# Depthwise convolution's image and taps in nine transfers, its last channel steps reordered, and the centring moved

**Profiler page.** The page is one execution under the profiler, slowest core; times in us unless marked ns, Lnnn a source line. Parts: engine busy times, 40 slices in busy tenths (PEclk is TensorE's granted clock), DMA queues, the critical chain, the costliest instruction groups (busy, mean ns, idle before and its releaser), DMA issues. The chain is left out here.

```text
span 1126.7 us, 21540 instructions
## 1 busy us (share of the span) xinstructions
PE 923.6 (82%) x7150; PEld 753.8 (67%) x7152; DVE 774.3 (69%) x1991; ACT 631.2 (56%) x1438; POOL 296.4 (26%) x371
## 2 busy tenths in 40 slices
PE   4599999783564879999808798989999668999998
PEld 4477888663453879999706576676666446777785
DVE  6465766786566844444337879778788747889997
ACT  0154444353433045555416768868687557888885
POOL 2176000143000754444178988100000000000000
PEclk8699999977576579999958999998999788999999
DMA  9233000000002012222220111000000015554430
GB/s 364 102 115 122 5 0 1 1 1 0 1 1 75 1 48 62 61 63 62 43 88 27 55 28 31 3 1 1 2 1 2 1 37 119 115 111 102 93 84 19
DMA packets 34661, 57.64 MB, mean 51 GB/s; under 512 B 5234, under 2 KB 19970, under 8 KB 33432
## 3 DMA queue, kind: packets, MB, share of 16 engines
q1 hardware_dynamic: 30232, 47.72, 15.2%
q0 software_dynamic: 4352, 8.92, 3.3%
HBM read 47.58 MB, written 9.04 MB: 50 GB/s over the span
## 5 line engine op out<-in xcount | busy, mean ns | idle before, releaser
L1982 PE MATMUL psum<-ident,f_prob 128*128 128x128 f32 x576 | 93.9, 291 | 23.5 <-ACT f_prob L2174 11.3
L2081 DVE TENSOR_REDUCE f_neg_max<-psum 128x1 f32<-128x128 f32 (+7 forms) x128 | 94.9, 747 | 16.6 <-PE psum L1968 15.3
L2174 ACT ACTIVATE f_prob<-psum,f_neg_max 128x128 f32<-128x128 f32 (+7 forms) x128 | 95.3, 745 | 17.4 <-DVE f_neg_max L2081 16.0
L1666 ACT ACTIVATE e_hid<-psum,f_b 128x512 f32<-128x512 f32 x128 | 87.5, 691 | 30.4 <-PE psum L90 28.6
L1734 DVE TENSOR_TENSOR e_weighted<-e_hid,e_gate_all 128x512 f32<-128x512 f32 x128 | 87.6, 685 | 10.8 <-DMA e_gate_all<-gate_rows 10.8
L1478 DVE TENSOR_TENSOR e_hid<-e_gate,psum 128x342 f32<-128x342 f32 x72 | 36.8, 511 | 79.8 <-ACT e_gate L1438 77.1
L1351 POOL DMA_INDIRECT e_x_in<-x_rows,e_gather_from x72 | 68.1, 946 | 80.8 <-PE psum L1372 74.7
L1982 PEld LDWEIGHTS psum<-ident,f_prob 128*128 128x128 f32 x576 | 65.1, 148 | 31.5 <-issue 14.8
L1443 ACT COPY e_hidT<-psum 128x128 f32<-128x128 f32 (+1 forms) x216 | 42.7, 271 | 54.0 <-PE psum L1386 54.0
L1867 POOL DMA_INDIRECT f_y_in<-y_rows,pair_slot x64 | 63.1, 986 | 36.2 <-POOLq L1340 18.8
L1966 PE MATMUL psum<-f_k,f_q 128*128 128x512 f32 (+3 forms) x192 | 70.0, 423 | 1.2 <-ACT f_prob L2174 1.2
(11 more groups left out here) (383 smaller groups left out, 2627.1 us busy)
## 6 DMA issues: line engine op xcount, KB each, us to landing
e_gate_all<-gate_rows SPq DMA_DIRECT2D x16, 1024.0 KB, 11.4
y_rows<-e_y_out SPq DMA_DIRECT2D x72, 64.0 KB
conv_x<-in_x_conv SPq DMA_DIRECT2D x3, 1216.0 KB, 14.5
conv_taps<-in_taps SPq DMA_DIRECT2D x3, 1024.0 KB, 16.5
b_stage<-in_w SPq DMA_DIRECT2D x4, 684.0 KB, 4.2
resid<-in_x_tok SPq DMA_DIRECT2D x1, 2048.0 KB, 22.1
x_rows<-y SPq DMA_DIRECT2D x1, 2048.0 KB, 9.1
y<-in_f SPq DMA_DIRECT2D x2, 1024.0 KB, 4.9
```

Source lines behind the costliest of these rows:

```text
L1666: s.activation(hid[n % HID][:], ps[:, n % 4], ACT.Gelu, bias=k.f1_b[:, n:n + 1]).then_inc(hid_taken, 1)
L1982: mm = t.transpose(TR[:, place(n, kb)], prob[n % 4][:, kb * P:kb * P + P], k.ident[:])
L2081: v.tensor_reduce(neg_max[:, n:n + 1], sc(n), AX.X, ALU.max, negate=True).then_inc(max_ready, 1)
L2174: s.activation(prob[n % 4][:, 0:(n // HEADS + 1) * P], sc(n), ACT.Exp, bias=neg_max[:, n:n + 1], accum_out=total[:, n:n + 1]).then_inc(pro ...
```

**Starting point.**

| what | us |
|---|---|
| time, three executions | 1125.55, 1127.39, 1127.85 |
| the profiled execution, its own time / its span | 1128.42 / 1126.7 |
| convolution on TensorE, first matmul to last | 6.63 to 48.32 |
| in it: TensorE busy / idle | 25.7 / 21.6 to 60 us, by line 342 |
| statistics of all 64 parts done on VectorE | 29.1 |
| MEAN out of TensorE / chain for VAR ready on VectorE | 41.5 / 42.75 |
| VAR out of TensorE / taken by VectorE | 45.3 / 45.63 |
| TensorE busy from 70 to 80 and from 80 to 90 us | 10.0 of 10, 10.0 of 10 |

**Task.**

```python
y = conv_general_dilated(_gn(x), dw_kernel, 'SAME', feature_group_count=128)   # x: 4 x 32 x 32 x 128
y = relu(y); y = (y - bn_mean) * (bn_gamma / sqrt(bn_var + BN_EPS)) + bn_beta
q, k, v = y @ wq, relu(y @ wk), y @ wv
x = x + softmax(q k^T * attn_scale) v @ wo
...
def _gn(v): return (g - mean(g)) / sqrt(var(g) + eps)    # 32 groups of 4 channels, over H, W and the 4 channels
```

**Patch.** The five pairs of transfers become nine, of one or two channels, the image two pieces ahead of the taps. Statistics and their aggregation alternate on VectorE. TensorE runs 14 steps before MEAN, one between MEAN and VAR, one behind VAR. The centring of images 2 and 3 moves from inside the first image's attention (steps 3 and 4) to ahead of it, and GpSimd starts to split weights only when all four images are centred.

```diff
@@ -181,7 +181,8 @@
         k.conv_sems.append(ctx.enter_context(nc.semaphore(name)))
         return k.conv_sems[-1]
 
-    CHUNKS = [(0, 2), (2, 4), (4, 8), (8, 12), (12, 16)]
+    CHUNKS = [(0, 1), (1, 2), (2, 4), (4, 6), (6, 8), (8, 10), (10, 12), (12, 14), (14, 16)]
+    AHEAD = 2
     x_loaded, bn_loaded = [sem(f"a_x_loaded{i}") for i in range(len(CHUNKS))], sem("a_bn_loaded")
     taps_loaded, kern_loaded = [sem(f"a_taps_loaded{i}") for i in range(len(CHUNKS))], sem("a_kern_loaded")
     zeroed, consts = sem("a_zeroed"), sem("a_consts")
@@ -211,9 +212,16 @@
         def _(sp):
             sp.dma_start(kern[:], a["kern"]).then_inc(kern_loaded, 16)
             flat_x, flat_t = xc[:].rearrange("p q i b r w -> p (q i) (b r w)"), taps[:].rearrange("p q i r j h -> p (q i) (r j h)")
-            for i, (lo, hi) in enumerate(CHUNKS):
-                sp.dma_start(flat_x[:, lo:hi], a["x_conv"][:, lo:hi]).then_inc(x_loaded[i], 16)
-                sp.dma_start(flat_t[:, lo:hi], a["taps"][:, lo:hi]).then_inc(taps_loaded[i], 16)
+            for i in range(len(CHUNKS) + AHEAD):
+                if i < len(CHUNKS):
+                    lo, hi = CHUNKS[i]
+                    sp.dma_start(flat_x[:, lo:hi], a["x_conv"][:, lo:hi]).then_inc(x_loaded[i], 16)
+                if i < AHEAD:
+                    lo, hi = CHUNKS[i]
+                    sp.dma_start(flat_t[:, lo:hi], a["taps"][:, lo:hi]).then_inc(taps_loaded[i], 16)
+                elif AHEAD <= i - AHEAD < len(CHUNKS):
+                    lo, hi = CHUNKS[i - AHEAD]
+                    sp.dma_start(flat_t[:, lo:hi], a["taps"][:, lo:hi]).then_inc(taps_loaded[i - AHEAD], 16)
             sp.dma_start(bn[:], a["bn"]).then_inc(bn_loaded, 16)
             for dst, src in k.attn_pairs:
                 sp.dma_start(dst, src).then_inc(k.attn_loaded, 16)
@@ -280,12 +288,12 @@
             for q in range(4):
                 for c in range(4 * q, 4 * q + 4):
                     dve.wait_ge(x_loaded[step_of[c]], 16)
-                for b in range(B):
-                    for r in range(4):
-                        v.bn_stats(parts[:, q * 16 + b * 4 + r], xc[:, q, :, b, r, 3:3 + W]).then_inc(counted, 1)
-                for n in range(q * 16, q * 16 + 16):
-                    dve.wait_ge(counted, n + 1)
-                    v.bn_aggr(mv[:, n], parts[:, n]).then_inc(agreed, 1)
+                for n in range(q * 16, q * 16 + 17):
+                    if n < q * 16 + 16:
+                        v.bn_stats(parts[:, n], xc[:, q, :, n // 4 % B, n % 4, 3:3 + W]).then_inc(counted, 1)
+                    if n > q * 16:
+                        dve.wait_ge(counted, n)
+                        v.bn_aggr(mv[:, n - 1], parts[:, n - 1]).then_inc(agreed, 1)
 
 
             dve.wait_ge(averaged, 1)
@@ -349,18 +357,22 @@
                 mm.then_inc(averaged, 1)
 
             pe.wait_ge(shared, 2)
+            def loaded(q, i):
+                pe.wait_ge(x_loaded[step_of[4 * q + i]], 16)
+                pe.wait_ge(taps_loaded[step_of[4 * q + i]], 16)
+
             for q in range(4):
-                for i in range(3):
-                    pe.wait_ge(x_loaded[step_of[4 * q + i]], 16)
-                    pe.wait_ge(taps_loaded[step_of[4 * q + i]], 16)
+                for i in range(4):
+                    if i == 3 and q < 2:
+                        continue
+                    loaded(q, i)
                     channels(q, i)
             pe.wait_ge(agreed, 64)
             average(MEAN, mv[:, :, 0])
-            channels(3, 3)
-            channels(2, 3)
+            loaded(1, 3)
+            channels(1, 3)
             pe.wait_ge(chain, 4)
             average(VAR, spread[:])
-            channels(1, 3)
             pe.wait_ge(means_taken, 1)
             pe.wait_ge(vars_taken, 1)
             channels(0, 3).then_inc(k.conv_done, 1)
@@ -433,6 +445,7 @@
 
             @block.gpsimd
             def _(pool):
+                pool.wait_ge(centred, B)
                 weights.split_loaded(pool, nc.gpsimd)
 
             @block.tensor
@@ -570,8 +583,6 @@
                             take_turned(m - 1)
                         if 3 <= m:
                             add(m - 3)
-                        if first and 3 <= m < 5:
-                            centre(m - 1)
                         if not first and 3 <= m < 3 + OWN_STEPS:
 
                             if m == 3:
@@ -587,6 +598,8 @@
                 centre(1)
                 take_low(0)
                 take_v(0)
+                centre(2)
+                centre(3)
                 batch(0, True, False)
                 dve.wait_ge(centred, B)
                 with dve.Fori(1, B - 1) as b:
```

**After the run.** The edit hardly moved the run time (+0.37%).

The changed kernel takes 1131.76 us (median of six, 1129.40 to 1133.56) against 1127.62 us of the kernel before (median of six, 1125.55 to 1128.35): 4.1 us more, ratio 1.0037, interval 1.0024 to 1.0049. The profiled execution took 1131.62 us with a span of 1129.9 us, against 1128.42 and 1126.7.

The account below looks back on a forecast made before the run. TensorE was taken to set the convolution's end, waiting for its own instructions. Waits of 0.8 us plus 1.3 us at the attention's start, less perhaps 0.6, gave 1.5 us more: 1128.9 us, range 1124.0 to 1132.0.

Parts of the forecast that it names:

- the sum: Whole kernel: 0.8 + 1.3 = 2.1 us more, less perhaps 0.6 for shorter instruction waits: 1.5 us slower, 1128.9 us.
- The case held likeliest: Whole kernel: time within 0.2% of the kernel before, chance 0.42; faster had 0.26, slower 0.32.
- TensorE waits for its own instructions, not for data: Convolution: gaps after every 127 or 128 records stay, TensorE leaves the last long one near 31 us; finer transfers bring nothing.
- Two waits for VectorE around the variance average: Convolution's end: TensorE waits for the average into VAR and the end of VectorE's chain, about 0.3 + 0.5 us.
- The moved centrings delay the first maximum by 1.3 us: Attention's start: VectorE is free for the first maximum at about 65.7 instead of 64.39 us; TensorE waits for it.
- Nothing won back later: After the attention's start: the 1.3 us lost there stay lost, with nothing regained afterwards.
- GpSimd's contention with the second centring costs nothing: Second centring: no longer stretched from 1.28 to 4.00 us, but the queries' low parts wait for TensorE and ScalarE anyway.
- The other side: Convolution: smaller transfers shrink the long gaps by some 5 of 7.8 us, giving 1124.5 us; faster by over 0.2%: 0.26.
- the 0.6 us allowed for shorter instruction waits: Convolution: perhaps 0.6 us gained as TensorE's instruction waits between smaller transfers get shorter.

**Why the prediction came out where it did.**

The prediction said 1128.9 us, 1.5 us slower; the change cost 4.1 us (ratio 1.0037, 1.0024 to 1.0049). The direction held. The time, 1131.76 us, lies inside the range, which ended at 1132.0, by 0.24 us, and that is luck: the sum left out two mechanisms that the traces show. The case held likeliest was a time within 0.2% (chance 0.42); what came, slower by over 0.2%, had 0.32.

The main cause that the runs show in the time is the order of the channel steps. With one step instead of two behind each of the two averages, TensorE and then the end of the block wait for what hangs on the averages. That reordering alone, on the old kernel, gave a ratio of 1.0014 (1.0003 to 1.0025), some 1.6 us. How the 1.6 us divide is not settled: in the changed kernel's trace the waits and the late end of the block make 1.3 us, while in the trace of the reordering alone one of the waits and the late end were missing and TensorE's clock had fallen in the last two steps (1.96 and 1.99 us in place of 1.16 and 1.26). The second cause is shown in the traces: the two centrings ahead of the first image's attention delay it by 1.04 us in both traces with them in which the clock stayed at its upper level there. In the time the centrings alone, with GpSimd held until they are done, are not clear of noise, 1.0005 (0.9993 to 1.0016). Nine transfers alone gave 1.0001 (0.9988 to 1.0014). With the centrings and GpSimd's wait put back the kernel still had 1.0018 (1.0009 to 1.0028). The parts alone add up to 0.20%, and the whole is 0.37%. The candidate for what is between is the fall of TensorE's clock behind its idle time: it cost 1.6 us in the changed kernel's trace, and it also came in the trace without GpSimd's wait. How often it falls over many executions was not measured, and the intervals are wide enough to hold the whole of the difference (the upper ends for the centrings alone and for all but the centrings, 1.0016 and 1.0028, add up to more than 1.0037). So that the clock's fall makes up the rest is not shown.

- *TensorE waits for its own instructions, not for data, so finer transfers bring nothing.* Borne out. With the data arriving in another order, its stretches still ended at records 348, 475, 602 and about 730, and the two long gaps were 1.65 and 5.42 us after 2.56 and 5.23 before. The stretch behind record 475 started at 29.73 to 31.27 us in the three traces with five transfers and at 29.64 to 30.89 in the five with nine. The transfers alone changed nothing measurable. That the gaps are instruction fetches is inferred: a stretch of 128 matmul records has as many weight loads, 256 instructions, and the convolution's 2048 such records come with eight packets on the instruction queue; no run took the residual's load away to see them shrink.
- *Two waits for VectorE around the variance average, 0.3 and 0.5 us.* They measured 0.19 and 0.47 us in the changed kernel. As the whole price of the reordering, put at 0.8 us, they were too little: it was 1.6 us by the ratio (0.3 to 2.8), and the next point has what was missing in the trace.
- *Missing: what else hangs on the variances.* With one step instead of two behind them, ScalarE's table load and the exponential behind it ended at 49.01, 0.66 us behind TensorE's last matmul at 48.35, and held the end of the block; in the kernel before they ended at 47.70, ahead of the last matmul at 48.32. In the three traces with both the steps and the centrings changed, all with the clock at its upper level in the last steps, the first transpose stood 0.96 to 0.98 us behind the last matmul, and 0.34 or 0.35 us in the three traces with four steps behind MEAN. No run took the table load away. The table load took 1.28 us. The Trainium skill, "ScalarE: Activation LUTs", section "What ACT_TABLE_LOAD costs", gives about 1283 ns for it, and the trace agrees.
- *The moved centrings delay the first maximum by 1.3 us.* Right in kind and nearly in size: 1.08 us in the changed kernel's trace, and 1.04 us more between first scores and fourth maximum with the centring alone.
- *"Nothing won back later", and no word of the clock.* This is the step that failed. The sum priced the delay as a shift and left out that TensorE's clock can fall behind a longer idle stretch. TensorE idled 2.49 us instead of 1.44, worked for about 1.3 us, and the granted clock then fell from 1.00 to 0.50 (the 1.2 GHz level) for some 3 us: a 512-column matmul took 0.63 instead of 0.39 us and eight transposes 1.81 instead of 1.03. The delay grew from 1.08 to 2.67 us. With one more 512-column matmul of about 1 us put into that idle stretch the clock stayed at 1.00 and the trace gave back 1.6 us; the kernel's ratio was 1.0028 (1.0016 to 1.0041), not apart from the changed kernel's.
- The fall is not certain at that length: with the centring alone TensorE idled 2.47 us and the clock stayed. In that trace the centring cost no more than its delay. So one trace with the extra matmul and a steady clock does not show that the matmul kept it; that longer idle time makes the fall likelier is argued, from falls behind 2.49 and 3.43 us and none behind 1.61 us or less at this place. The Trainium skill, "TensorE: Matmul & The Clock Gate", section "What's actually happening", says that the number of slow matmuls at a start differs from run to run of the same kernel, as the chip's look at the activity is not tied to the program; the trace agrees: in the block behind the convolution the clock came back at such different times that the keys' projection took 1.88 us in one execution and 2.99 us in another, and two idle stretches of the same length had two outcomes.
- *GpSimd's contention with the second centring costs nothing, and so its end wins nothing.* Borne out: the centring fell from 4.00 to 1.24 us, and the queries' low parts after it still waited 2.04 us for ScalarE. With GpSimd's wait removed again, the kernel kept its time (1.0037), though without it the moved pair of centrings took 3.39 us instead of 2.47; the two effects were not separated. The Trainium skill, "SBUF — State Buffer", section "SBUF: two separate sides", says that VectorE and GpSimd share a pair of ports that one instruction locks as a whole. The trace of the kernel before agrees: the centring recorded from 54.59 to 58.59 ended 1.08 us behind GpSimd's subtraction, which ran from 54.43 to 57.51.
- *The other side: the long gaps shrink by 5 of 7.8 us.* They shrank by 0.7 us. Of the 0.6 us allowed for shorter instruction waits TensorE had 0.54, by its restart behind record 475, and the two waits for VectorE, 0.66 us, took that back: its last matmul ended 0.03 us later than before.

**What to carry to other kernels.**

Before work is moved from behind an average to ahead of it, list all that hangs on the average on every engine, a table load for the next stage too: the work behind it may be what hides them. An idle stretch newly made on TensorE is priced with a second case in which the clock falls behind it, here 1.6 us on top of a delay of 1.1 in one trace. A gap that comes at the same instruction counts, whatever the data do, is not cured by earlier data.

**What the runs showed of the hardware.**

- From record 348 on, TensorE's stretches in the convolution end every 127 or 128 records in all eight traces. With the data queue empty, the starts of such stretches in the kernel before are 4.44 us apart at granted clock 0.50 (35.64 to 40.08). In the kernel with the steps alone they are 3.68 and 4.22 us apart at 1.00 (34.16, 37.84 and 42.06), of which 2.08 us is work. At the upper clock level this chain of small matmuls is thus bound by something that does not get faster with the clock. The idle time it leaves, 1.6 to 2.1 us a stretch, stood ahead of the clock's fall in two traces; in a third, gaps of 1.87 and 1.58 us were followed by none.
- The same kernel's executions spread by 1129.40 to 1133.56 us, as much as the effect. The profiled executions with the same order of steps differ by up to 2.1 us already at the end of the convolution, and the clock rises and falls at other points in each. A difference in one pair of traces is no verdict here; the stages that repeat in all traces of a kind are.
